# Value projections and mixed values stored with the head column on the outer free axis

### What does this kernel compute?

```
x = x + 0.5 * ffn(layernorm(x)); x = x + delta(layernorm(x)); x = x + 0.5 * ffn(layernorm(x))

def ffn(x):                                   # H = 16 heads, DH = 64, E = 8 experts
    q, k   = x @ Wq[h].T, x @ Wk[h].T         # (b, h, t, d)
    w, sel = top_k(x @ Ws[h].T, 2)
    mix_v  = sum_k sigmoid(w_k) * one_hot(sel_k)        # (b, t, h, e)
    proj_v = x @ Wv[e].T                                # (b, t, e, d)
    v      = einsum('bthe,bted->bhtd', mix_v, proj_v)
    attn   = softmax(q k^T / 8) @ v
    mask_o = one_hot(top_k(x @ Wd[h].T, 2)).sum()       # (b, t, h, e)
    return einsum('bthe,bthd,efd->btf', mask_o, attn, Wo)
```

### What was edited?

In `pv`, `pvT`, `vm` and `v` the column index d of a head becomes the outermost free axis. Both transposes of VectorE then read and write contiguous runs. ScalarE's two copies read their banks at a step of 64 elements and write runs of eight elements (`vm`: neighbouring elements; `pv`: every second element). TensorE reads the columns of `pvT` (moving operand) and of `v` (stationary operand) at a step of 32 elements. Sizes and the order of the work are the same.

```diff
-        pv = sb("pv", [P, NT, E, 2, DH])
-        pvT = sb("pvT", [P, NL, DH])
-        vm = sb("vm", [P, NL, DH])
-        v = sb("v", [P, NT * H, DH])
+        pv = sb("pv", [P, DH, NT, E, 2])
+        pvT = sb("pvT", [P, DH, NL])
+        vm = sb("vm", [P, DH, NL])
+        v = sb("v", [P, DH, NT * H])
@@
-        f_vm = vm[:, :, :].rearrange("p l d -> p (l d)")
+        f_vm = vm[:, :, :].rearrange("p d l -> p (d l)")
@@ VectorE
-                        dve.transpose(pvT[:, :, :].rearrange("p l d -> p d l"),
-                                      pv[:, :, :, :, :].rearrange("p n e x d -> p d (n e x)")).then_inc(pvT_ready, 1)
+                        dve.transpose(pvT[:, :, :], pv[:, :, :, :, :].rearrange("p d n e x -> p d (n e x)")).then_inc(pvT_ready, 1)
@@
-                            dve.transpose(v[:, :, :].rearrange("p g d -> p d g"),
-                                          vm[:, :, :].rearrange("p l d -> p d l")).then_inc(v_ready, 1)
+                            dve.transpose(v[:, :, :], vm[:, :, :]).then_inc(v_ready, 1)
@@ ScalarE
-                        act.activation(pv[:, t, :, 0, :], read(f"pv{t}")[:, :].rearrange("p (e d) -> p e d", d=DH),
+                        act.activation(pv[:, :, t, :, 0], read(f"pv{t}")[:, :].rearrange("p (e d) -> p d e", d=DH),
@@
-                            act.activation(vm[:, 8 * j:8 * j + 8, :], read(name)[:, :].rearrange("p (l d) -> p l d", d=DH),
+                            act.activation(vm[:, :, 8 * j:8 * j + 8], read(name)[:, :].rearrange("p (l d) -> p d l", d=DH),
@@ TensorE
-                                    last = pe.matmul(o[32 * j:32 * j + 32, L * half:L * half + L], v[:, H * tj + h, 32 * half:32 * half + 32],
+                                    last = pe.matmul(o[32 * j:32 * j + 32, L * half:L * half + L], v[:, 32 * half:32 * half + 32, H * tj + h],
@@
-                                                     pvT[r, 8 * j + k, :], start=True, stop=True)
+                                                     pvT[r, :, 8 * j + k], start=True, stop=True)
```

### What does the profiler show before the change?

One profiled execution on the slowest core, in us unless ns is written; L12 is line 12 of the kernel. 1 busy time (PEld: TensorE's weight loads), 2 busy tenths in 40 slices (PEclk: granted clock), 3 DMA queues, 4 the chain that ended last, 5 costly groups with the idle time before them and its releaser, 6 DMA issues.

```text
span 1249.4 us, 32014 instructions
## 1 busy us (share of the span) xinstructions
PE 1085.1 (87%) x13914; PEld 832.7 (67%) x13914; DVE 815.5 (65%) x1474; ACT 537.8 (43%) x1088; POOL 270.9 (22%) x273
## 2 busy tenths in 40 slices
PE   5788989898998985788898987888989898898985
PEld 4666767676676764677777766666767676676763
DVE  5877767786877732566666664676857786876721
ACT  3344454554544443233333331345454554454442
POOL 6212122223132112111111101112222213122111
PEclk8799989998998998899999996898989998998988
DMA  3000000000000000000000000000000000000001
GB/s 97 1 1 6 1 6 2 5 2 5 6 1 6 2 6 6 1 3 3 3 3 3 3 3 1 2 1 6 2 5 2 6 4 3 6 2 6 2 5 39
DMA packets 12457, 8.23 MB, mean 7 GB/s; under 512 B 2976, under 2 KB 12320, under 8 KB 12320
## 3 DMA queue, kind: packets, MB, share of 16 engines
q1 hardware_dynamic: 11504, 5.79, 1.7%
q10 hardware_dynamic: 816, 0.39, 0.1%
HBM read 3.04 MB, written 1.05 MB: 3 GB/s over the span
## 4 chain that ended last, share of the span: by engine, by line
PE 60%; DVE 24%; issue 9%; POOL 3%; ACT 2%; DMA 1%; SPq 0%; DVEq 0%; POOLq 0%; ACTq 0%
PE bank L1220 7%; PE bank L1367 6%; DVE negm L886 6%; PE bank L1255 5%; DVE pvT L874 5%; PE bank L1196 4%; PE bank L1204 4%; PE bank L1205 3%; PE bank L1207 3%; PE bank L1206 3%; PE bank L1225 3%; DVE qkl L880 3%; PE bank L1180 3%; PE bank L1284 2%; PE bank L1187 2%
## 5 line engine op out<-in xcount | busy, mean ns | idle before, releaser
L1001 ACT ACTIVATE PT<-bank 128x512 f32<-128x512 f32 x256 | 153.1, 599 | 118.2 <-PE bank L1207 116.6
L886 DVE TENSOR_REDUCE negm<-bank 128x2 f32<-128x512 f32 x256 | 165.4, 692 | 47.4 <-PE bank L1196 47.3
L880 DVE TENSOR_TENSOR qkl<-bank,qkh 128x512 fp32r<-128x512 f32 x128 | 88.3, 689 | 116.8 <-ACT qkh L1014 116.3
L659 POOL TENSOR_TENSOR bdo<-maskP,own 128x512 f32<-128x512 f32 x64 | 102.2, 1625 | 264.5 <-DMA maskP<-maskT 264.5
L652 POOL TENSOR_TENSOR bdv<-mixT,own_half 128x512 f32<-128x512 f32 x64 | 84.4, 1349 | 266.0 <-DVE mixT L870 266.0
L1014 ACT ACTIVATE qkh<-bank 128x512 fp32r<-128x512 f32 x128 | 76.5, 598 | 140.0 <-PE bank L1189 136.5
L1220 PE MATMUL bank<-PT,v 128*32 128x256 f32 x2048 | 123.8, 382 | 1.6 <-ACT PT L1001 1.6
L1196 PE MATMUL bank<-xTh,qkh 128*128 128x256 f32 x512 | 101.8, 313 | 22.3 <-DVE negm L886 21.2
L1204 PE MATMUL bank<-qkh,keyh 128*128 128x512 f32 x256 | 118.7, 464 | 0.0
L1196 PEld LDWEIGHTS bank<-xTh,qkh 128*128 128x128 f32 x512 | 78.1, 199 | 50.3 <-issue 37.3
L1284 PE MATMUL bank<-bdo,aT 128*64 128x64 f32 x1024 | 49.9, 270 | 69.2 <-issue 52.2
(11 more groups left out here) (218 smaller groups left out, 2070.0 us busy)
## 6 DMA issues: line engine op xcount, KB each, us to landing
maskP<-maskT SPq DMA_DIRECT2D x64, 32.0 KB, 1.9
x<-L_attn_hidden_states SPq DMA_DIRECT2D x1, 896.0 KB, 8.8
out<-x SPq DMA_DIRECT2D x1, 896.0 KB, 4.8
bdv<-L_ffn_Wq SPq DMA_DIRECT2D x1, 512.0 KB, 5.0
bdv<-L_ffn_Wk SPq DMA_DIRECT2D x1, 512.0 KB, 7.2
bdv<-L_ffn_Wv ACTq DMA_DIRECT2D x1, 256.0 KB, 5.8
bdv<-L_ffn_Wo SPq DMA_DIRECT2D x1, 256.0 KB, 7.7
x<-L_attn_hidden_states SPq DMA_DIRECT2D x1, 128.0 KB, 2.7
```

What stands on the lines that cost most here:

```text
L659: pool.tensor_tensor(bdo[:, j:j + 8, :, :], maskP[:, :, j:j + 8].rearrange("p e l -> p l e").unsqueeze(2).to_broadcast([P, 8, 8, E]), own4 ...
L880: dve.tensor_tensor(qkl[:, c, :, :], bank[b][:, :].rearrange("p (a t) -> p a t", a=2), qkh[:, c, :, :].bitcast(F32), ALU.subtract).then_in ...
L886: dve.tensor_reduce(negm[:, :, h], bank[b][:, :].rearrange("p (n j) -> p n j", n=NT), X, ALU.max, negate=True).then_inc(free[b], 1)
L1001: act.activation(PT[:, slot:slot + 2, t, :], read(f"ST{c}{t}")[:, :].rearrange("p (a i) -> p a i", a=2), ACT.Exp, scale=DH ** -0.5).then_i ...
```

### What were the times without the change?

| | |
|---|---|
| time, median of 3 runs | 1258.22 us (1256.47 to 1261.33) |
| profiled execution, its own time | 1251.16 us |
| its span | 1249.4 us |
| granted TensorE clock, mean | 0.929 |
| busy: PE, weight load, DVE, ACT, POOL | 87%, 67%, 65%, 43%, 22% |
| chain that ended last | PE 60%, DVE 24%, issue 9%, POOL 3%, ACT 2%, DMA 1% |

### Did it help?

Change in run time: -0.87%.

The changed kernel takes 1246.08 us (median of 15 runs, 1232.51 to 1256.41), the kernel before 1256.26 us beside it (15 runs, 1249.21 to 1261.33): ratio 0.9913, 95% interval 0.9886 to 0.9939. That is 0.9% faster, some 10 us; 1207 us was predicted. The ratio and its interval leave out three runs of the changed kernel (1254.00 to 1256.41 us) that count as slow, being over 1.5% above its fastest. The profiled execution has a span of 1244.4 us at a mean granted clock of 0.946.

What follows compares the result with a forecast made beforehand. The prediction put both VectorE transposes' savings on the path: 35 us (pvT) plus 32 us (v), 67 us together, giving 1191 us; 16 us for TensorE's strided read made 1207 us, range 1188 to 1270.

Steps and rivals of the forecast that it cites:

- a quarter of the mixing's time for a strided read: TensorE's value mixing reading pvT at a 128-byte step: 16 us added, a quarter of its about 62 us in the chain.
- the strongest way to the other side: TensorE's strided mixing takes twice the time, 62 us, plus v's slower weight load: about 1270 us; slower had chance 0.25.
- the two gains: VectorE's shorter transposes of pvT and v, both on the path: 35 us and 32 us, together 67 us.
- The saving on `v`: VectorE's v transpose 2.3 us shorter, cutting TensorE's idle time before the output mixing in 14 turns: 32 us.
- The saving on `pvT`: VectorE's pvT transpose, about 62 of its 71 us in the chain, 2.2 us shorter in 16 turns: 35 us.
- The transposes' new length: VectorE's two 128x2048 transposes on contiguous runs: 2.25 us each, from 4.42 us (pvT) and 4.52 us (v).
- ScalarE's order of writing: ScalarE writes pv and vm in another order, in runs of 8 elements at 4 or 8 bytes: nothing added.
- the prediction's rival: TensorE's strided weight load for the attended values adds 15 us or more, beside mixing's 62 us; slower had chance 0.25.

### Why was the prediction half right: the gain came, the price was three times what was put down?

**What decided.** TensorE reads the 64 columns of `pvT` as the moving operand at a 128-byte step, and a bank of the value mixing takes 1.89 us where it took 1.08 us; the 64 banks of the 16 turns make 52 us, all of them on the path. One such bank in the chain, before and after (start us, us):

```profile
265.25 1.08 PE bank L1255 x32
262.10 1.89 PE bank L1253 x32
```

With the read alone put back to neighbouring elements the changed kernel took 1199.41 us (47 us less, or 43 by the ratios to the kernel before); with that read alone put into the kernel before, 1307.87 us and not 1250.98. So the price is 43 to 57 us by the medians. Added over the stretches of a turn that hold the mixing, the traces give 50 us for either pair (328.5 to 379.0 us, 343.0 to 392.9 us). It ate most of a gain of some 52 us (1250.98 to 1199.41). The medians hold more than these stretches: the work from the last `v` of the first FFN phase to the first `pvT` of the second took from 307.2 us at a granted clock of 0.95, in the kernel before, to 325.3 us at 0.87, in the kernel with the half on `pv` and `pvT` alone, and why is not known.

**The step that failed: a quarter of the mixing's time for a strided read.** The prediction took 16 us, a quarter of the 62 us that the mixing held in the chain, for lack of a row with such a read; twice the time (62 us) was named as the strongest way to the other side. Measured: 1.75 times. The one sign that the traces of before had, VectorE's and ScalarE's doubled time for each element at such steps (4.4 us and not an estimated 2.25 for 2048 elements; 641 and not 381 ns for 256), pointed at nearly that, and should have been the likeliest case. With 52 us in place of 16 the sum (1258 us, less 67 for the two gains, plus this price) gives 1243 us, near the measured 1246 us. That agreement is partly luck, since the two gains in the same sum were both mis-sized, in opposite directions:

**The saving on `v`: right place, larger than stated.** The prediction put 2.3 us a turn in TensorE's wait ahead of the output mixing, 32 us. The wait fell by 29 us (52.2 to 22.8 us). But the half of the change on `vm` and `v` alone took 1204.96 us, 46 us under the kernel before. What was not seen is TensorE's clock after that wait. In the rows below (a stretch's length, the busy us of PE, PEld, DVE, ACT and POOL, then the clock as a share of 2.4 GHz) the first lies ahead of the wait, the second is the wait, the third comes behind it. Before, TensorE stood idle some 4.1 us in the turn below, the granted clock fell during it, and the first work after it ran at the lower of the two levels, 1.2 GHz (0.50):

```profile
281.00:284.80 3.80, 3.80 (x52) 1.68 (x50) 3.73 (x6) 2.23 (x5) 0.00 (x0) 1.00 0.13 39
284.81:288.88 4.07, 0.00 (x1) 0.03 (x1) 3.93 (x5) 0.34 (x1) 3.64 (x3) 0.76 0.00 0
288.88:292.85 3.97, 3.97 (x35) 2.82 (x36) 0.45 (x1) 1.55 (x4) 2.97 (x2) 0.50 0.00 0
```

With the shorter wait the clock stays up in most turns. Of the 14 stretches between the `v` and the `pvT` transpose 12 had a mean clock of 0.91 to 0.95 before, and 3 had 0.95 after, the others 0.99 or 1.00. The length of the wait alone does not decide it: in two turns of the changed kernel, after waits of 2.26 and 2.27 us, the clock fell in the first and not in the second:

```profile
285.05:287.31 2.26, 0.00 (x0) 0.03 (x1) 2.23 (x2) 0.37 (x1) 2.26 (x3) 1.00 0.00 0
287.31:291.60 4.29, 4.29 (x38) 2.91 (x39) 0.45 (x1) 2.20 (x5) 2.98 (x2) 0.65 0.00 0
...
396.79:399.06 2.27, 0.00 (x1) 0.03 (x1) 2.24 (x2) 0.38 (x1) 2.27 (x3) 1.00 0.00 0
399.06:403.35 4.29, 4.29 (x46) 3.39 (x47) 0.45 (x1) 2.88 (x7) 3.00 (x2) 1.00 0.00 0
```

Over the 14 stretches TensorE's idle time fell by 25 us (59.0 to 34.0), and its busy time, for the same instructions, by 19 us more (444.4 to 425.7). That the shorter wait is what kept the clock up is read from these rows and not shown; no run held the clock apart from the wait.

**The saving on `pvT`: on the chain, yet worth less than half.** The prediction took 35 us, since nearly all of this transpose's time stood in the chain. Measured: from the kernel before to the changed kernel with the mixing read at neighbouring elements, a stretch from the `pvT` transpose to the next `v` goes from 19.44 to 18.77 us, 0.7 us less and not 2.2; over all 16 it is 14 us (343.0 to 328.5). The medians say 16 us where the read is strided on both sides (1307.87 to 1292.27) and 6 us where it is not and `v` already has its new layout (1204.96 to 1199.41). The reason lies in the kernel before. While VectorE is at the transpose, TensorE works through other products, and comes to wait for VectorE only once, 0.46 us (start us, us, engine, line; in brackets the idle time before):

```profile
255.45 4.47 DVE L874 STREAM_TRANSPOSE pvT<-pv 128x2048 f32<-128x2048 f32 x1
...
255.52 0.40 PE L1207 MATMUL bank<-nmT,sel 128*128 128x512 f32 x1
...
257.95 1.93 PE L1220 MATMUL bank<-PT,v 128*32 128x256 f32 x32
259.70 1.05 PE L1225 MATMUL bank<-PT,ones 128*32 128x256 f32 x16
261.20 1.01 PE L1196 MATMUL bank<-xTh,qkh 128*128 128x256 f32 x4 [0.46 <-DVE negm L886]
```

The stretch held 18.95 us of TensorE's work in 19.44 us, so a shortening on VectorE could win little more than that half microsecond of idle time. The chain showed VectorE there because it ended last by that half microsecond, not because TensorE had nothing to do. The half of the change on `pv` and `pvT` alone, with this small saving against the price of the read, lost: 1292.27 us against 1250.98.

**What held.** The transposes' new length (2.25 us estimated, 2.3 measured). ScalarE's order of writing, put at nothing, cost next to nothing: 1 ns more for a copy to `vm`, 69 ns for one to `pv`, 2 us of busy time over its 32 copies; no run took it apart. And TensorE's strided weight load of `v` is nearly free, though a load grew from 109 to 168 ns on average: it runs behind the products of 256 columns, and a group of 32 went from 1.86 to 1.92 us, some 4 us in all, where the prediction's rival had 15 or more.

**The rule behind the price.** With the four mixing banks at steps of 8, 16, 32 and 64 bytes, a bank took 1.08, 1.99, 2.01 and 1.91 us: the price is there whole when the step goes from 8 to 16 bytes, and a longer step adds nothing (no step between the two was run). The Trainium skill, SBUF — State Buffer, section Specifications (TRN2), says that the memory has lines of 16 bytes and that full bandwidth needs two hits in each. These four times agree with it.

**In sum**, by the stretches of the traces: 44 us less between `v` and `pvT` (wait and clock), 14 us less from there to the next `v` for the shorter transpose, 50 us more for the strided read (379.0 against 328.5 us for the kernel that differs only in it). That makes 8 us less. The spans of the traces before and after differ by 5 us, as the work outside these stretches took 3 us more, and the medians by 10 us.

### What carries over to other kernels?

A layout has its writer and its reader on different engines: price the step for each. Here it cost 52 us where TensorE, busy for 97% of the stretch, streams the values as a moving operand, and some 4 us where a weight load hides behind long products. The best part of the change was its half on `vm` and `v`, 1204.96 us; the other half moved time from VectorE, which had slack, to TensorE, which had nearly none. Before a chain's share is taken as a gain, look at how busy the other engine is in the same stretch: here its 0.5 us of idle time, and not the 2.2 us of the chain, told what could be won (0.7 us).

### What was not expected of the hardware?

A moving operand of 64 float32 columns at a step of 16 to 128 bytes makes the products 1.75 to 1.86 times as long (1.89 to 2.01 us a bank against 1.08), while 8 bytes cost nothing. And where a wait of TensorE was cut from 3.7 to 1.6 us a turn (52.2 and 22.8 us over 14), more than the wait came back: over 14 stretches 25 us of idle time and 19 us of busy time, with the granted clock at 0.91 to 0.95 in 12 of them before and at 0.95 in 3 of them after.
